# Bilinear interaction on eight cores: stores as halves of alternate rows, with another number under way

### What does this kernel compute?

```python
i_idx, j_idx = jnp.triu_indices(nf, k=1)
v_i = feature_emb[:, i_idx, :]
v_j = feature_emb[:, j_idx, :]
proj = jnp.einsum('bpd,pde->bpe', v_i, bilinear_W)
return proj * v_j
```

### What does the change do?

Every store becomes two DMAs, one of the even rows and one of the odd rows of the tile (64 rows, 496 KB each), each with its own semaphore. Before half-store number 2s+h is issued, all halves up to 2s+h-n have landed, with n = 5 for steps 0 to 23, 4 for steps 24 to 29 and 3 for steps 30 and 31. VectorE waits for both halves before it writes a stage buffer again. The 16 stage buffers, the loads and the arithmetic stay.

```diff
-    IN_FLIGHT = 2
+    def halves_under_way(s):
+        return 5 if s < STEPS - 8 else 4 if s < STEPS - 2 else 3
...
-        stored = [sem(f"stored{r}") for r in range(STAGES)]
+        stored = [[sem(f"stored{r}_{h}") for h in range(2)] for r in range(STAGES)]
...
+            landed = 0
             for s in range(STEPS):
                 c, t = divmod(s, TILES)
-                if s >= IN_FLIGHT:
-                    f = s - IN_FLIGHT
-                    sp.wait_ge(stored[f % STAGES], 16 * (f // STAGES + 1))
-                sp.wait_ge(unit_done, UNITS * (s + 1))
-                sp.dma_start(out_v[c, t, :, :], stage[:, s % STAGES, :]).then_inc(stored[s % STAGES], 16)
-            for s in range(STEPS - IN_FLIGHT, STEPS):
-                sp.wait_ge(stored[s % STAGES], 16 * (s // STAGES + 1))
+                for h in range(2):
+                    for n in range(landed, 2 * s + h - halves_under_way(s) + 1):
+                        sp.wait_ge(stored[n // 2 % STAGES][n % 2], 16 * (n // 2 // STAGES + 1))
+                        landed = n + 1
+                    if h == 0:
+                        sp.wait_ge(unit_done, UNITS * (s + 1))
+                    sp.dma_start(out_v[c, t, h::2, :],
+                                 stage[h::2, s % STAGES, :]).then_inc(stored[s % STAGES][h], 16)
+            for n in range(2 * STEPS - halves_under_way(STEPS - 1), 2 * STEPS):
+                sp.wait_ge(stored[n // 2 % STAGES][n % 2], 16 * (n // 2 // STAGES + 1))
...
-                    dve.wait_ge(stored[s % STAGES], 16 * (s // STAGES))
+                    for h in range(2):
+                        dve.wait_ge(stored[s % STAGES][h], 16 * (s // STAGES))
```

### What did one profiled run look like?

One profiled execution on the slowest core, in us unless ns is written; L12 is line 12 of the kernel. 1 busy time (PEld: TensorE's weight loads), 2 busy tenths in 40 slices (PEclk: granted clock), 3 DMA queues, 4 the chain that ended last, 5 costly groups with the idle time before them and its releaser, 6 DMA issues.

```text
span 122.7 us, 1280 instructions; the slowest of 8 cores (120.6 to 122.7 us)
## 1 busy us (share of the span) xinstructions
PE 79.4 (65%) x440; PEld 40.7 (33%) x440; DVE 78.3 (64%) x156; ACT 10.6 (9%) x17; POOL 0.7 (1%) x6
## 2 busy tenths in 40 slices
PE   0001289799998989889899999999998840000000
PEld 0000045344444535445354464554554400000000
DVE  0000016779899898989999999999999990000000
ACT  4000100110110101101011010110110000000000
POOL 2000000000000000000000000000000000000000
PEclk9999999999999999999999999999999998555555
DMA  2989999999999969998899999996969999999995
GB/s 34 311 270 308 342 331 321 338 322 438 383 347 352 318 238 380 398 347 323 334 349 352 362 380 365 347 349 225 401 243 414 370 360 349 349 354 352 344 360 228
DMA packets 6261, 40.77 MB, mean 332 GB/s; under 512 B 624, under 2 KB 624, under 8 KB 6256
## 3 DMA queue, kind: packets, MB, share of 16 engines
q1 hardware_dynamic: 6256, 40.70, 92.2%
HBM read 8.19 MB, written 32.51 MB: 332 GB/s over the span
## 4 chain that ended last, share of the span: by engine, by line
DVE 31%; PE 30%; DMA 10%; issue 9%; SPq 1%; ACT 1%; DVEq 0%
PE slot L203 24%; DVE stage L252 24%; DMA x_sb<-x 10%; DVE stage L243 7%; PE turn_bank L187 5%; ACT xT L169 1%; SPq L129 1%; SPq L125 0%; DVEq L235 0%
## 5 line engine op out<-in xcount | busy, mean ns | idle before, releaser
L203 PE MATMUL slot<-w_raw,xT 64*128 64x448 f32 (+12 forms) x376 | 70.2, 491 | 7.1 <-DVE stage L252 4.0
L252 DVE TENSOR_TENSOR stage<-slot,x_sb 128x448 f32<-128x448 f32 (+12 forms) x124 | 52.9, 484 | 20.2 <-PE slot L203 19.7
L203 PEld LDWEIGHTS slot<-w_raw,xT 64*128 64x128 f32 x376 | 33.9, 191 | 37.0 <-issue 15.3
L243 DVE TENSOR_TENSOR stage<-slot,x_sb 128x960 f32<-128x960 f32 (+7 forms) x32 | 29.4, 919 | 2.8 <-PE slot L203 2.6
L187 PE MATMUL turn_bank<-ident,x_sb 128*128 128x128 f32 x64 | 11.2, 296 | 13.6 <-DMA x_sb<-x 13.6
L169 ACT COPY xT<-turn_bank 128x512 f32<-128x512 f32 x16 | 9.4, 585 | 80.6 <-PE turn_bank L187 80.6
L187 PEld LDWEIGHTS turn_bank<-ident,x_sb 128*128 128x128 f32 x64 | 6.9, 145 | 21.6 <-issue 16.5
L169 ACT ACT_TABLE_LOAD x1 | 1.3, 1283 | 0.7 <-PEq L300 0.7
L155 POOL TENSOR_SCALAR_AFFINE_SELECT ident<-ident 128x128 f32<-128x128 f32 x1 | 0.3, 292 | 0.2 <-POOL ident L153 0.2
L153 POOL MEMSET ident<- 128x128 f32 x1 | 0.2, 204 | 0.3 <-POOLq L300 0.3
L300 POOL MEMSET const-bfloat16-1.0<- 128x1 bf16 x1 | 0.1, 101 | 0.0
## 6 DMA issues: line engine op xcount, KB each, us to landing
out<-stage SPq DMA_DIRECT2D x32, 992.0 KB, 5.8
x_sb<-x SPq DMA_DIRECT2D x4, 1008.0 KB, 13.2
w_raw<-w SPq DMA_DIRECT2D x1, 2976.0 KB, 24.7
w_raw<-w SPq DMA_DIRECT2D x2, 496.0 KB, 7.0
```

Source lines behind the costliest of these rows:

```text
L203: nc.tensor.matmul(slot[number % SLOTS][:, half * BANK:half * BANK + (q - p) * E], stacked[half * D:(half + 1) * D, g, s % 2, :], w_raw[ha ...
L243: done = nc.vector.tensor_tensor(bass.AP(out_a.tensor, out_a.offset, [out_a.ap[0], ((b - a) * E, 2), (E, n), (1, E)]), slot[number % SLOTS ...
L252: done = nc.vector.tensor_tensor(stage[:, s % STAGES, a * E:(a + q - p) * E].rearrange("b (p e) -> b p e", e=E), slot[number % SLOTS][:, h ...
```

### How long did it take before?

| what | value |
|---|---|
| time, median of 3 runs | 124.2 us (123.87 to 124.47) |
| the profiled execution's own time | 124.36 us |
| its span, slowest core | 122.7 us |
| spans of the eight cores | 120.6 to 122.7 us |
| PE, DVE, ACT busy | 79.4, 78.3, 10.6 us |
| moved by DMA | 40.77 MB, mean 332 GB/s |
| of that: HBM read, written | 8.19 MB, 32.51 MB |

### Faster or slower?

About level: a run takes 0.48% more time than it did.

The changed kernel takes 124.88 us (median of 22 runs, 124.44 to 125.59), against 124.4 us for the kernel before, measured beside it 22 times. The ratio is 1.0048, 95% interval 1.0028 to 1.0067: slower by about half a per cent, where 123.1 us had been forecast.

The account below looks back on a forecast made before the run. The prediction took DMA store traffic to bound the kernel: 124.2 us, less 1.7 us from holes filled at about 350 GB/s, plus 0.6 us for 32 further DMAs, gave 123.1 us, with a range of 121.2 to 125.0 us.

Parts of the forecast that it names:

- what limits is the store traffic and not computing: Whole kernel: DMA traffic sets the end; TensorE and VectorE are done by about 105 us, and stores run on.
- the sum: Whole kernel: 124.2 us, less 1.7 for filled holes, plus 0.6 for further DMAs, makes 123.1 us.
- The step that failed first: Stores under computation, 75 us: five halves under way close most holes, raising 342 GB/s to 350, a gain of 1.7 us.
- The holes that the prediction counted: Windows from 60 to 95 us: mean DMA share 0.88 at 342 GB/s, one window 0.74 at 268.
- The step that failed next: End of the kernel: the taper leaves the drain at 1.5 to 2 stores, as before, so the end changes little.
- The term for the 32 further DMAs: All stores: 32 more completion packets for each engine, at 20 ns of a saturated engine, cost 0.6 us.
- The strongest way to a slower time: Stores: limits already reached, holes recover nothing, completion packets cost 1.6 us, giving 125.8 us; slower by over 0.5%: chance 0.25.

### Why was the prediction wrong?

The main cause: the stores were already moved at nearly the rate that two neighbouring cores share (cores 0 and 1, 2 and 3, and so on), so more stores under way had next to nothing to gain. What they did was to let some DMA engines of a core run ahead of the others, more so on the even cores. Near the end the change reduces the number under way, from five half-stores to four at step 24 and to three at step 30, here called the taper. There the even cores waited longer for their slowest engines, and the odd cores moved more. The mean span of the eight cores is 121.83 us before the change (51 runs, taken beside the experiments) and 121.83 us after it (22 runs). Only its distribution changed: the even cores went from 122.14 to 123.28 us, the odd ones from 121.51 to 120.39 us, and the slowest core sets the time.

That what limits is the store traffic and not computing was right. TensorE and VectorE are as busy as before, and the kernel ends over 20 us after them. That 124.88 us still lies in the range given, 121.2 to 125.0 us, is no merit of the sum: it forecast a gain of 1.1 us, and there was a loss of 0.5 us.

**The step that failed first** read the holes in the traffic of one core, a DMA share of 0.88 at 342 GB/s, as lost time, and expected 1.7 us back by filling them to 350 GB/s. In the same windows, 60 to 95 us, the slowest core of the changed kernel has a share of 0.95 and again 342 GB/s, with store packets of the same bytes taking 362 ns in place of 335 ns (mean of the eight cores, 40 to 90 us). The four pairs' mean from 40 to 90 us, the sum of both cores' rates with each packet's bytes spread over its time, went only from 693 to 698 GB/s, 0.7% of 50 us, or 0.4 us. The prediction looked at one core alone, and at the slowest: there it moved 339 GB/s while its neighbour moved 355. It did see that a share of 0.86 gave 357 GB/s in one window and 1.02 gave 352 in another, and so priced the rate and not the share; but it took the low rate of one core for the rate of all. With three whole stores under way and nothing else changed, the share was 0.98 at 346 GB/s, and the kernel took 126.29 us, 1.5% more than before.

That the two cores of a pair limit each other shows at the end, where the odd cores finish first: a packet on the four even cores then takes 306 ns, and took 357 to 364 ns from 40 to 90 us, at about the same share. The limit holds over some microseconds and not at each moment, and so a hole is made up for: behind the hole of core 0 at 98 to 100 us both cores of the pair moved over 400 GB/s for 2 us (409 and 437). The kernel before did the same: of the microseconds from 40 to 118 us in which the engines of both cores of a pair were over 90% busy, 39 of 188 had packets under 320 ns on both, and 16 of 245 in the changed kernel. The holes that the prediction counted were mostly paid back already.

The Trainium skill, "HBM Reference", section "Specifications (TRN2)", says that the two cores of a memory domain share its bandwidth, about 358 GB/s for each when both stream, and that a core alone reaches about 425. The trace agrees: 347 and 352 GB/s side by side, and 433 on core 0 once core 1 had finished. Over 2 us it does not hold: behind the hole the two moved 846 GB/s together.

**The step that failed next** took the drain to be as before, since 1.5 to 2 stores would be under way at the end. What counts at the end is how far the engines have drifted apart by then. The time from the first to the last of a store's 16 completions, one of each engine, was 1.4 to 1.8 us before the change and 4.1 to 4.3 us on the even cores with five halves under way. It can be paid in two ways. With five halves kept to the end, about two of 16 engines work alone for the last 2 to 3 us: 126.16 us. With the taper, the issues stop until the laggards have caught up: on core 0 SyncE waits 3.0 us for a landing at step 24, which VectorE had finished 14 us earlier. Core 0 falls to 151 GB/s from 98 to 100 us and to 127 from 116 to 118 us, and what it loses goes first to its neighbour. From 96 to 104 us a pair moves 707 GB/s, against 711 before the change, the even core 312 in place of 356 and the odd one 395 in place of 356. The hole of the last step is not made up for so near the end: from 112 to 118 us a pair moves 636 GB/s in place of 709, 10% of 6 us, or 0.6 us. On the other side, the last half ends tidily, with 0.4 to 0.8 us from its first to its last completion, and the mean span did not grow.

Each step of the taper sets the cores of a pair further apart. From 90 to 118 us an even and an odd core moved 358 and 358 GB/s in the mean before the change, 345 and 358 with five halves to the end, 338 and 363 with five and then four, and 325 and 363 with the whole taper. All the same the taper is the better way by 1.0%, and its last part, three halves for the last two steps, is worth 0.8% by itself (125.98 us without it), but it does not get back to the even end of the kernel before.

The depth and the taper are enough for such a loss without any halving: a kernel with whole stores, three under way up to step 23 and two from there on, took 124.83 us, ratio 1.0038 (1.0013 to 1.0064), with the even cores at 123.08 us and the odd ones at 121.05.

**The term for the 32 further DMAs**, 0.6 us, was a guess without a row, and came out about right: halved with the schedule of before, the kernel took 124.71 us, ratio 1.0037 (1.0004 to 1.0070). It came out right by luck, as the reason given, completion packets on a saturated engine, is not shown. In the trace a packet of 4 bytes has a mean of 10 ns, so 32 of them would be 0.3 us of each engine, and the engines were not saturated in that run (shares of 0.92 to 0.95 from 40 to 90 us). Its 0.4% and the 0.4% of depth and taper in whole stores do not add up: the whole change costs 0.5%, and the intervals are too wide to say how it divides between them. What the halving alone did not bring is most of the uneven end: the even cores ended 1.1 us after the odd ones with it, 2.0 us with depth and taper in whole stores, 2.9 us with the whole change, and 0.6 us before.

**The strongest way to a slower time** as the prediction had it, the memory or the engines at their limit so that nothing is recovered in the holes, was nearly right in its first half. Its price, 1.6 us for the completion packets, was not: the loss was the uneven end.

What stays open: why some engines of a core lag behind the others, and why the even cores have it worse. Every kernel with three whole stores, or with four or five halves issued one at each landing, showed it, on the even cores most; no run changed which engines serve which rows of a whole store. Also, the slowest core's span grew by 0.9 us (mean of the runs, 122.72 to 123.65 us) where the mean time of the same runs grew by 0.6 us (124.35 to 124.97). The time exceeds the slowest span by 1.3 us in every kernel with halves and by 1.45 to 1.69 us in those with whole stores, so the halving takes 0.3 us from what lies outside the spans; why, no run shows.

### What carries over to other kernels?

Before a hole in one core's DMA traffic is priced as lost time, add the rates of the cores that share a limit: if the sum over some tens of microseconds stays flat while the share rises, a deeper queue mostly lengthens the packets. The number of stores under way can be too small or too large. Here three halves left 683 GB/s a pair and took 125.0 us, two whole stores took 124.4 us, and three whole stores let the engines drift apart and took 126.3 us. If a deep queue is needed in the middle, reduce it before the end (three whole stores and then two took 124.8 us), and look at the spread between neighbouring cores and not only at the slowest one.

### What did the runs show of the hardware?

With nothing changed but which rows a half holds, the kernel with both halves issued together took 124.71 us with alternate rows and 134.04 us with rows 0 to 63 and 64 to 127. A packet of the same 7,936 bytes took 393 ns in place of 341 ns, and two neighbours moved 306 and 315 GB/s, though up to two halves of each block were under way at once and the share was 0.97. By the Trainium skill, "SBUF — State Buffer", section "Door 1: The DMA port swizzle", partitions 0 to 63 reach only eight of the 16 DMA ports of the SBUF and 64 to 127 the other eight, so a transfer from one block has half the ports. The run agrees in direction, by 7.5% of the time; that the ports are the mechanism it does not show, as the order in which the rows are written to memory changed too.

The even and the odd core of a pair are not alike: with five halves under way to the end, the even cores ended at 124.61 us and the odd ones at 121.70 us in the mean of six runs, and before the change at 122.14 and 121.51 us.
